# Experts' products of a gated transformer block, made in four column strips of 32 tokens

## The chip, the cores and the metric

One core of a Trainium2 chip runs the whole program. The metric is the device time of one execution, in microseconds (us); lower is better. TensorE is called PE (its weight loads PEld), VectorE DVE, ScalarE ACT, GpSimd POOL, SyncE SP.

## The reference, cut to what matters

There are 32 tiles of 128 tokens with 256 features, all in float32. Every tile goes through a small gated attention and then through a feed-forward part that is the sum of a dense MLP and of 32 chosen experts per token:

```python
# per token t: 4 heads x 8 experts, found by two top-8 searches over 128 keys each
indices = ...                                   # (tokens, 4, 8), of 4096 experts
down = down_embed[indices]; up = up_embed[indices]
w = einsum('btd,bthkd->bthk', h, down)
w = silu(w) * softmax(scores)
experts_states = einsum('bthk,bthkd->btd', w, up)
out = x + tanh(g) * (mlp(h) + experts_states)
```

## The kernel before, in words

27 of the 32 tiles are "gathered" tiles (the list `G`); 5 are "dense" tiles (`DT`), whose experts are computed by full matrix products over the whole table and are spread over several windows. A window is the work on one gathered tile and has eight segments; window `win` holds the expert work of tile `win`, while the next tile's attention, key search and index work is made beside it.

For a gathered tile, POOL fetches one table row per token and slot with an indirect DMA (line 454), 32 slots in eight groups of four; the rows go into `rows`, a ring of six groups. DVE makes the dot product of each row's first half with `h` (line 703), ACT applies silu (878), DVE multiplies by the share of the softmax (713). ACT then turns the column of weights of one slot into a 128x128 diagonal matrix by scaling the identity (`diags`, line 886; three groups of such matrices, `DIAGS`). PE multiplies each diagonal matrix with the second halves of the rows and adds up the results of all slots in the PSUM bank `ps_g` (`experts`, lines 1055 on, the product on line 1069). The rows of expert number 4095, which the gather leaves out, are treated as a slot of their own, from `last_sb` and `diag_last`; so a tile has 33 products, one more in its first group. The last product of a group counts up `rows_used`, for which POOL waits before it overwrites a ring group (`need(pool, rows_used, ...)`), ACT before it overwrites diagonal matrices, and DVE before it finishes the tile (`finish`, line 730).

Each engine has its own instruction stream, written out in a fixed order. On PE, segment by segment: `sims` of the next tile (segment 1, line 1033), `experts` of the group two back, the second half of the former tile's MLP product (`mlp_down`, line 1055) or the turn of the next tile's `h` (1025) in segment 0, small attention products (1001 to 1017), `mlp_up` (1045), `mlp_down` (1055), and then the parts of the dense tiles (1045, 1055, 1088, 1098, 1107). The MLP's second product adds into the same bank `ps_g` as the experts, with all 128 rows of output. PE works through this stream in order, so whatever `experts` takes is in front of everything behind it.

Every product of two float32 tiles appears in the trace as two records of weight load and matmul, "first" and "second" record in what follows: 27 tiles x 33 products give 1782 of each kind for line 1069. At startup `fold_keys` (line 1122) makes products whose operands have 64 rows rather than 128.

`QUAD` is 32 and `P` is 128. `ps_g` is one bank of 128 partitions x 512 float32, of which columns 0 to 255 are used here.

Of the kernel before, what the change touches and what calls it, by code (L numbers as in the profile page):

```python
# [14 lines left out]
P = 128  # L15
# [34 lines left out]
def need(eng, sem, value):  # L50

    if value > 0:
        eng.wait_ge(sem, value)
# [29 lines left out]
def gated_block(nc, x, ctx, attn_w, cols, wq, keys_t, table, last_row, wg_t, wu_t, wd_t,  # L83
                consts, iota8, CG, out):
    B, _, D = x.shape
# [8 lines left out]
    SLOTS = HEADS * TOPK  # L94
# [7 lines left out]
    DIAGS = 3  # L102
    QUAD = 32
# [91 lines left out]
    with ExitStack() as stack:  # L195
        def sb(name, shape, dt=F32):
            return stack.enter_context(nc.sbuf_tensor(name, shape, dt))

        def bank(name):
            return stack.enter_context(nc.psum_tensor(name, [P, 512], F32))  # L200
# [64 lines left out]
        diag = sb("diag", [P, DIAGS, GS, P])  # L265
        diag_last = sb("diag_last", [P, P])
# [22 lines left out]
        ps_g = bank("ps_g")  # L289
# [706 lines left out]
        def _(pe):  # L996
# [62 lines left out]
            def experts(n):  # L1059

                c, g = G[n // GROUPS], n % GROUPS
                pe.wait_ge(diag_ready, n + 1)
                if g == 0:

                    need(pe, g_finished, c.i)
                for j in range(0 if g == 0 else 1, GS + 1):
                    s = GS * g + j
                    up = last_sb[:, D:2 * D] if s == 0 else rows[:, GS * (n % RING) + j - 1, D:2 * D]
                    made = pe.matmul(ps_g[:, 0:D], diag[:, n % DIAGS, j - 1, :] if j else diag_last[:, :], up,  # L1069
                                     start=(s == 0), stop=(s == SLOTS))  # L1070
                made.then_inc(rows_used, 1)

            def turn_table(k):
# [71 lines left out]
            def window(win):  # L1145
                c = G[win] if win < windows else None
                n = G[win + 1] if win + 1 < windows else None
                for seg in range(GROUPS):
# [3 lines left out]
                    if group > 1:  # L1152
                        experts(group - 2)
# [34 lines left out]
            for win in range(windows):  # L1188
                window(win)
            experts(GROUPS * gathered_tiles - 2)  # L1190
            mlp_down(G[gathered_tiles - 1], 1)
            experts(GROUPS * gathered_tiles - 1)


# [48 lines left out]
```

## Time and profile before

| | |
|---|---|
| median of 3 runs | 1321.1 us (1320.38 to 1321.43) |
| profiled execution, its own time | 1321.23 us |
| its span, first to last instruction | 1319.4 us |
| mean granted TensorE clock | 0.972 of full speed |
| PE busy | 1146.1 us (87%) |
| PE weight loads busy | 971.2 us (74%) |
| DVE busy | 992.5 us (75%) |
| POOL busy | 919.9 us (70%) |
| ACT busy | 563.5 us (43%) |

Busy time is the union of an engine's instructions. A matmul's record lasts longer than the time after which the next may start, since matmuls are pipelined; what counts in a burst is the distance from start to start. The end of a matmul is modelled by the profiler. The span is the time from the first to the last instruction, and the execution's own time is 1.8 us longer.

### The profile page before, as it was taken

How to read it: one execution, taken by the hardware profiler on the slowest of the kernel's cores; microseconds unless marked ns; L12 is line 12 of the kernel's file. 1: busy time of each engine (PE TensorE's matmuls, PEld its weight loads, DVE VectorE, ACT ScalarE, POOL GpSimd, SP SyncE). 2: the span in 40 equal slices, each digit the busy share in tenths (PEclk: the TensorE clock that was granted, in tenths of full speed). 3: DMA queues.
4: the chain of work that ended last, by engine and by line, in shares of the span. 5: the costliest groups of instructions: out<-in, count | busy, mean ns of one | idle time of the engine just before them, and what ended most of it. 6: DMA issues, size and time to landing. Idle time of an engine off the chain costs nothing. (4 is left out here: it accounts for less than half of the span.)

```text
span 1319.4 us, 22839 instructions
## 1 busy us (share of the span) xinstructions
PE 1146.1 (87%) x6360; PEld 971.2 (74%) x6360; DVE 992.5 (75%) x5131; ACT 563.5 (43%) x1505; POOL 919.9 (70%) x876
## 2 busy tenths in 40 slices
PE   5487878899888889988888998889889997988998
PEld 4275577788767778877678887768878776877887
DVE  5877886778788867877877876897787688777653
ACT  1253344544334464433545443444643434454343
POOL 3677566677766776776677677667767766676774
PEclk9699899999999999999999999999999999999999
DMA  4333222133322122432222232322223232112232
GB/s 163 103 98 92 65 76 61 52 96 94 115 55 59 51 61 72 115 95 68 59 56 53 74 108 78 88 66 52 60 69 110 76 88 64 44 44 55 81 96 68
DMA packets 109727, 101.52 MB, mean 77 GB/s; under 512 B 47596, under 2 KB 84588, under 8 KB 109152
## 3 DMA queue, kind: packets, MB, share of 16 engines
q0 software_dynamic: 69120, 57.72, 17.3%
q1 hardware_dynamic: 40048, 42.21, 10.1%
q8 instruction: 50, 0.82, 0.3%
q14 instruction: 77, 0.63, 0.2%
q10 hardware_dynamic: 432, 0.14, 0.0%
HBM read 264.64 MB, written 4.19 MB: 204 GB/s over the span
## 5 line engine op out<-in xcount | busy, mean ns | idle before, releaser
L454 POOL DMA_INDIRECT rows<-in_table,idx x864 | 907.1, 1050 | 387.1 <-issue 264.4
L1069 PE MATMUL ps_g<-rows,diag 128*128 128x256 f32 x1728 | 427.4, 392 | 54.2 <-ACT diag L886 54.2
L886 ACT ACTIVATE diag<-consts_sb,w 128x128 f32<-128x128 f32 x864 | 275.4, 389 | 405.0 <-DVE w L713 404.9
L1069 PEld LDWEIGHTS ps_g<-rows,diag 128*128 128x128 f32 x1728 | 327.9, 196 | 123.8 <-ACT diag L886 69.2
L703 DVE CUSTOM_DVE_ANT_0 products<-h,rows 128x256 f32<-128x256 f32 x864 | 347.2, 418 | 23.1 <-DMA rows<-in_table,idx 17.4
L1033 PE MATMUL ps_sim<-wk_sb,ht_g 128*128 128x512 f32 x216 | 106.1, 637 | 22.4 <-ACT ht_g L867 11.2
L1045 PE MATMUL ps_u<-ht_g,wu_sb 128*128 128x128 f32 x864 | 110.7, 283 | 14.5 <-DVE mlp_m L721 14.5
L1045 PEld LDWEIGHTS ps_u<-ht_g,wu_sb 128*128 128x128 f32 x864 | 105.2, 199 | 15.5 <-DVE mlp_m L721 15.5
L1045 PE MATMUL ps_a<-ht_g,wg_sb 128*128 128x128 f32 x864 | 106.4, 276 | 0.0
L1045 PEld LDWEIGHTS ps_a<-ht_g,wg_sb 128*128 128x128 f32 x864 | 103.8, 192 | 2.0
L1055 PE MATMUL ps_g<-wd_sb,mlp_m 128*128 128x256 f32 x432 | 102.9, 381 | 0.0
L1033 PEld LDWEIGHTS ps_sim<-wk_sb,ht_g 128*128 128x128 f32 x216 | 41.5, 203 | 69.2 <-issue 51.5
L878 ACT ACTIVATE silu<-dots 128x5 f32<-128x5 f32 (+1 forms) x216 | 43.5, 201 | 107.1 <-DVE dots L703 104.4
L1055 PEld LDWEIGHTS ps_g<-wd_sb,mlp_m 128*128 128x128 f32 x432 | 81.3, 190 | 10.6
L713 DVE TENSOR_TENSOR w<-silu,pv 128x5 f32<-128x5 f32 (+1 forms) x216 | 35.2, 163 | 63.6 <-ACT silu L878 63.2
L1098 PE MATMUL ps_sim<-ht_d,down_t 128*128 128x128 f32 x640 | 78.6, 276 | 0.0
L1098 PEld LDWEIGHTS ps_sim<-ht_d,down_t 128*128 128x128 f32 x640 | 76.1, 192 | 1.0
L1107 PE MATMUL ps_d<-up_sb,weight_t 128*128 128x256 f32 x320 | 74.6, 381 | 0.0
L703 DVE DVE_READ_ACCUMULATOR2_ANT dots<- 128x1 f32 x864 | 71.2, 82 | 0.0
L469 DVE SCALAR_TENSOR_TENSOR sc<-sc 128x1 f32<-128x1 f32 x288 | 63.3, 220 | 8.9
L1107 PEld LDWEIGHTS ps_d<-up_sb,weight_t 128*128 128x128 f32 x320 | 60.2, 190 | 7.9
L576 DVE FIND_INDEX8 top_ix_g<-top_g,ps_sim 128x8 uint16<-128x128 f32 x216 | 58.0, 291 | 0.0
(139 smaller groups left out, 1386.0 us busy)
## 6 DMA issues: line engine op xcount, KB each, us to landing
up_sb<-in_table SPq DMA_DIRECT2D x48, 512.0 KB
rows<-in_table,idx POOLq DMA_INDIRECT x864
x_sb<-in_x SPq DMA_DIRECT2D x32, 128.0 KB, 2.3
ctx_sb<-in_ctx SPq DMA_DIRECT2D x32, 128.0 KB, 2.9
out_y<-o_sb SPq DMA_DIRECT2D x32, 128.0 KB
wg_sb<-in_wg_t SPq DMA_DIRECT2D x1, 1024.0 KB, 8.7
wu_sb<-in_wu_t SPq DMA_DIRECT2D x1, 1024.0 KB, 10.6
wd_sb<-in_wd_t SPq DMA_DIRECT2D x1, 1024.0 KB, 12.6
```

What stands on the lines that cost most here:

```text
L454: pool.indirect_dma_start(rows[:, GS * (n % RING) + j, :], None, table, bass.IndirectOffsetOnAxis(ap=idx[:, c.i % 2, GS * g + j:GS * g + j ...
L469: chain.did(dve.scalar_tensor_tensor(out=scratch, in0=y, scalar=y, in1=hv, op0=ALU.mult, op1=ALU.mult))
L576: made = dve.max_index(top_ix_of[n.dense][:, ph, :], top_of[n.dense][:, ph, :], sim(ph))
L703: made = dve.tensor_tensor_reduce(products[:, s % GS, :], h[:, c.i % 2, :], rows[:, GS * (n % RING) + s % GS, 0:D], 1.0, 0.0, ALU.mult, AL ...
L878: act.activation(silu[:, c.i % 2, a:b], dots[:, c.i % 2, a:b], ACT.Silu).then_inc(silu_ready, 1)
L886: made = act.activation(diag[:, n % DIAGS, j - 1, :] if j else diag_last[:, :], ident, ACT.Copy, scale=w[:, c.i % 2, GS * g + j:GS * g + j ...
L1033: made = pe.matmul(ps_sim[f][:, :], ht_of(n)[:, kt, :], wk_sb[:, kt, 512 * f:512 * (f + 1)], start=(kt == 0), stop=(kt == KT - 1))
L1045: made = pe.matmul(of[:, P * q:P * (q + 1)], weights_[:, kt, cols_], ht_of(n)[:, kt, :], start=(kt == 0), stop=(kt == KT - 1))
L1055: made = pe.matmul((ps_d if n.dense else ps_g)[:, 0:D], mlp_m[:, gates[key] % 2, P * q:P * (q + 1)], wd_sb[:, HC * hf + q, :], start=(n.de ...
L1069: made = pe.matmul(ps_g[:, 0:D], diag[:, n % DIAGS, j - 1, :] if j else diag_last[:, :], up, start=(s == 0), stop=(s == SLOTS))
L1098: made = pe.matmul(of[:, P * j:P * (j + 1)], down_t[:, kt, row:row + P], ht_of(d)[:, kt, :], start=(kt == 0), stop=(kt == KT - 1))
L1107: made = pe.matmul(ps_d[:, 0:D], weight_t[:, P * (XC * k + j):P * (XC * k + j + 1)], up_sb[:, k % 2, j, :], start=False, stop=(k == BLOCKS ...
```

## The change

On line 1069 the one product of 128 stationary columns becomes a loop over four strips. Strip b takes columns 32b to 32b+31 of the diagonal matrix as stationary operand and writes partitions 32b to 32b+31 of `ps_g`. The moving operand, all 128 rows and 256 columns of `up`, is the same for each strip. Nothing else is changed: the diagonal matrices are made as before, the count `rows_used` is raised by the last strip of a group's last product, and every other product keeps its form.

```diff
                     up = last_sb[:, D:2 * D] if s == 0 else rows[:, GS * (n % RING) + j - 1, D:2 * D]
-                    made = pe.matmul(ps_g[:, 0:D], diag[:, n % DIAGS, j - 1, :] if j else diag_last[:, :], up,
-                                     start=(s == 0), stop=(s == SLOTS))
+                    weight = diag[:, n % DIAGS, j - 1, :] if j else diag_last[:, :]
+                    for b in range(P // QUAD):
+                        strip = slice(QUAD * b, QUAD * (b + 1))
+                        made = pe.matmul(ps_g[strip, 0:D], weight[:, strip], up, start=(s == 0), stop=(s == SLOTS))
                 made.then_inc(rows_used, 1)
```

## Rows read from the trace of the kernel before

**Rows 1.** The page, part 1: busy us (share of the span) and instructions.
```profile
PE 1146.1 (87%) x6360; PEld 971.2 (74%) x6360; DVE 992.5 (75%) x5131; ACT 563.5 (43%) x1505; POOL 919.9 (70%) x876
```

**Rows 2.** Busy time by stretch: stretch, length, engines with counts, clock, DMA.
```profile
0.00:100.00 100.00, 64.19 (x276) 48.12 (x277) 69.11 (x351) 29.82 (x78) 61.73 (x60) 0.88 0.40 120
...
500.00:700.00 200.00, 181.48 (x1021) 155.50 (x1020) 160.83 (x846) 84.99 (x235) 145.06 (x138) 0.98 0.28 78
...
1300.00:1319.40 19.40, 15.15 (x79) 12.65 (x77) 5.97 (x27) 5.56 (x19) 5.98 (x6) 1.00 0.16 46
```

**Rows 3.** The chain of waits, 1209 to 1242 us: start, length, what.
```profile
1210.83 1.99 PE ps_g L1069 x8
1212.83 1.78 PE ps_a L1045 x16
1214.61 1.79 PE ps_u L1045 x16
1216.40 1.73 PE ps_g L1069 x8
1218.13 1.78 PE ps_sim L1098 x16
...
1239.37 3.44 PE ps_sim L1033 x8
```

**Rows 4.** Who waited for whom: us in total, times, longest.
```profile
POOL rows L454 <- PE ps_g L1069: 105.1, 74, 6.6
PE ps_g L1069 <- ACT diag L886: 55.9, 45, 2.8
PE ps_g L1069 <- DVE o_sb L730: 19.9, 16, 2.7
PE ps_sim L1033 <- ACT ht_g L867: 11.2, 9, 2.4
PE ps_sim L1033 <- ACT scored L929: 8.1, 9, 1.1
PE ps_a L1025 <- DVE h L556: 8.0, 6, 1.6
```

**Rows 5.** Busy time of line 1069 alone, whole span: PE, PEld, clock, DMA.
```profile
0.00:1319.40 1319.40, 440.89 (x1782) 336.63 (x1782) 0.97 0.28 77
```

**Rows 6.** Line 1069: durations in ns, min/median/max, first and last start.
```profile
L1069 PEld LDWEIGHTS ps_g<-rows,diag x1728: 186/190/338, 58.4 to 1316.1; 128*128 128x128 f32 x192
L1069 PE MATMUL ps_g<-rows,diag x1728: 379/379/796, 58.6 to 1316.4; 128*128 128x256 f32 x192
```

**Rows 7.** Timeline of PE and PEld, 700 to 706 us: start, length.
```profile
701.17 1.89 PE L1069 MATMUL ps_g<-rows,diag 128*128 128x256 f32 x8
...
704.90 1.95 PE L1045 MATMUL ps_u<-ht_g,wu_sb 128*128 128x128 f32 x16
...
701.06 1.60 PEld L1069 LDWEIGHTS ps_g<-rows,diag 128*128 128x128 f32 x8
```

**Rows 8.** Timeline of PEld at 1004 us: two weight loads that wait for nothing.
```profile
1004.24 0.30 PEld L1033 LDWEIGHTS ps_sim<-wk_sb,ht_g 128*128 128x128 f32 x2
```

**Rows 9.** Timeline of PE at startup, from 128-row to 64-row operands.
```profile
11.95 0.58 PE L1017 MATMUL ps_p<-sc,consts_sb 128*128 128x1 f32 x2 [0.76 <-DVE sc L523]
12.47 3.77 PE L1122 MATMUL ps_sim<-weight_t 64*128 64x128 f32 x16
```

**Rows 10.** Timeline of POOL at 1297 us: two gathers in a row.
```profile
1296.25 1.00 POOL L454 DMA_INDIRECT rows<-in_table,idx  x1 [0.30 <-issue]
...
1297.56 0.99 POOL L454 DMA_INDIRECT rows<-in_table,idx  x1 [0.30 <-issue]
```

**Rows 11.** The page, part 3: queues that carry instructions, packets, MB, share.
```profile
q8 instruction: 50, 0.82, 0.3%
q14 instruction: 77, 0.63, 0.2%
```

## The prediction

> **What bounds the kernel now.** I read the busy shares first: PE is busy 1146.1 of 1319.4 us, more than any other engine [rows 1]. The stretches say the same of the middle of the run: PE 181 of 200 us, DVE 161, POOL 145 between 500 and 700 us, and the granted clock is 0.98, that is the 2.4 GHz level [rows 2]. The 173.3 us in which PE is not busy are 35.8 in the first 100 us, 4.3 in the last 19.4 us, and 133.2 between. The chain of waits shows what a full stretch looks like: one PE burst ends where the next begins, with nothing between [rows 3]. POOL is the second candidate. It issues a gather every 1.3 us [rows 10], 864 of them, so 1123 us, and it also waits 105.1 us for the experts' products to free a ring group [rows 4]. So both engines are near full, and more time on PE goes into the end time nearly one for one; less time on PE would soon be caught by POOL.
>
> **What one product costs.** Line 1069 has 1782 matmul records [rows 5], two for each of 891 products. A burst of eight lasts 1.89 us and one record 379 ns [rows 6, 7], so records start (1.89 - 0.379)/7 = 0.216 us apart; eight make the 1.73 us of the chain [rows 3]. All together: 1782 x 0.216 = 385 us. Weight loads are hidden beside this: eight starting in 1.60 - 0.19 = 1.41 us keep step with the matmuls [rows 7]. The distance is twice that of the 128-column records, (1.95 - 0.28)/15 = 0.111 us [rows 7]: it goes with the columns of the moving operand, and these stay 256 in every strip.
>
> **The change part by part.** It removes 1782 records and adds 7128, each with all 256 moving columns and only 32 stationary ones. Everything hangs on how far records of different strips run side by side. No row shows two matmuls streaming at once, since all of them use all 128 output columns. The bounds from rows: one after the other, 7128 x 0.216 = 1540 us, which is 1155 more; four at a time, 7128 x 0.054 = 385 us, nothing more. An even gain below nothing in streaming has no source, since the moving operand is as long as before.
>
> I choose between them by the order of the records. A product's two records follow each other on the same strip of the array: strip 0 first, strip 0 second, strip 1 first, and so on. The second record of strip 0 must wait 0.216 us for the first, as it does now. What stands behind it in PE's stream starts no earlier than it does. Strip 1's first record can then run beside strip 0's second, but strip 1's second must wait again. So each strip costs one distance of 0.216 us, a product 4 x 0.216 = 0.864 us against 0.432 us now, and 891 x 0.432 = 385 us are added. This takes it that strips do overlap; it is the middle of the two bounds in ratio (a record per 0.108 us).
>
> Issue: a pair of load and matmul every 0.111 us is what the 128-column bursts show [rows 7], and there the streaming sets it, so PE can issue at least that fast. If it could issue no faster, the strips would take 7128 x 0.111 = 791 us, 406 more: the same answer as pairing. The instructions' bytes grow too: 5346 more pairs on 1.45 MB that took 0.5% of the DMA engines [rows 11]; tripled, still under 2%, so nothing.
>
> Change of form: PE passes from full-width products to strips and back in each of 27 x 8 = 216 groups, 432 changes. If at each the pipe must empty, the cost is what a record lasts beyond the next one's start, 0.379 - 0.216 = 0.163 us; if the next weights also load only then, 0.190 us more [rows 6]. So 0 to 0.353 us, 0 to 152 us in all. The only change of form in the trace, from 128-row to 64-row operands, shows no gap: the 64-row burst starts at 12.47 us while the record before lasts till 12.53 us [rows 9]; but whether it is a like case is open. I take the middle value, 0.163 us x 432 = 70 us. The Trainium skill, TensorEngine Tiling (Array Packing), section Tiling Modes, says that changing the mode, unlike changing the strip, drains TensorE; by that the term stands between 70 and 152 us, by the 64-row rows it would be 0.
>
> What hides it: nothing in the middle of the run, where PE is the bound. Behind `experts` on PE stand `mlp_down`, `turn_h`, the attention products and the dense tiles' parts; all come later by its length, and with them POOL (by `rows_used`), ACT's diagonals and DVE's finish. They then have slack, which removes most of PE's own waits: the 55.9 us for diagonals go, because ACT and DVE get a group's work done while PE is still on the group before. What stays are round trips that begin on PE itself: 19.9 (finish), 11.2 (turned h), 8.1 (scores) and 8.0 us (h), about 47 [rows 4], and the start and the end, 35.8 + 4.3 = 40 us [rows 2].
>
> The sum: 1146.1 + 385 + 70 + 40 + 47 = 1688 us of span, and 1.8 us around it (1321.23 - 1319.4) gives 1690. The profiled execution is 0.1 us above the median of the runs, so nothing is to be corrected.
>
> **The rivals.**
> *Serial.* Strips do not overlap at all; each record takes 0.216 us. For it: every row has records one behind the other, also where a product of 64 rows leaves half of the array empty, (3.77 - 0.43)/15 = 0.223 us in the slow first stretch [rows 9], no shorter for it. Against it: those records all use the same part of the array, so they had nothing to run beside. 1146 + 1155 + 70 + 40 + 47 + 2 = 2460 us; with no cost for the changes 2390, with the full one 2540.
>
> *Overlap with bare weight loads.* As in the forecast, but the next strip's weights can load only once the strip before has turned to its second record. Two loads that wait for nothing take 0.30 us, one 0.19, so 128 columns stream in 0.11 us after 0.08 us of start [rows 6, 8]; 32 columns then take about 0.108 us. A strip costs 0.216 + 0.108 = 0.324 us, a product 1.296, and 891 x (1.296 - 0.432) = 770 us are added: about 2075 us. Against it: loads run ahead of matmuls now [rows 7].
>
> *Full overlap, changes of form paid.* All four strips stream at once, and both records of a strip queue without holding back the next strip. Then only the 0 to 152 us of the changes are added, 70 in the middle: 1390 us. It needs a pair issued every 0.054 us; each 0.01 us more costs 7128 x 0.01 = 71 us. The Trainium skill, TensorE: Matmul & The Clock Gate, Part 3, states that strips of columns run at once, some 4 ns apart, and that matmuls start and end in program order. By the first half this rival holds; by both halves together, two records on one strip force the pairing of my forecast.
>
> *Not slower.* The same overlap, and the changes cost nothing either, as the 64-row rows suggest. The first weight load of a burst that waited for diagonals is shorter by 0.08 us; 45 such waits [rows 4] give back at most 3.6 us. Result 1318 to 1321 us. It decides only if the pair's issue is at or below 0.054 us and the change of form is free at once; POOL's 1123 us of gathers keep any gain small.
>
> That the change doesn't do what it says (four instructions merged to one) has nothing for it: four outputs with own weights are four instructions.
>
> **How the numbers follow.** Paired overlap (or an issue limit near 0.11 us) 0.38, about 1620 to 1770 by the cost of the changes; serial 0.30; bare weight loads 0.13; full overlap with changes paid 0.13; not slower 0.06. The likeliest gives 1690 us. The range leaves out the two last cases, except for their upper edge (an issue of 0.07 us adds 114 us), and the topmost values of the serial one: 1430 to 2500 us. A difference under 0.2% can't be told from none here. Of the last case's 0.06 I give 0.02 to faster and 0.04 to same; slower has 0.94.
>
> **What would show it.** In a strip burst the mean distance of matmul starts tells the case: 0.108 us (paired), 0.216 (serial), 0.162 (bare loads), 0.054 (full). A gap ahead of each strip burst and behind it, where the stream before ran without one, is the change of form. PE's share should rise well above 90% in the middle, the wait of POOL for `ps_g` from 105.1 us to several hundred, and PE's wait for ACT's diagonals should nearly go. DVE, ACT and POOL busy times stay as they are. I am wrong on the size if starts are not 0.108 us apart, and on the direction if they are 0.054 us apart with no gaps around. A granted clock under 0.9 in the middle would be a cost that I have not counted.

## The result

The changed kernel takes 1355.4 us (median of 3 runs, 1353.6 to 1356.9) against 1321.1 us: 1.026 times as long, 95% interval 1.0237 to 1.0283. It is slower, as forecast, but by 34 us and not by the 370 us of the forecast, and it lies below the range of 1430 to 2500 us. The strips run four at a time, which the forecast had taken as a rival with a chance of 0.13.

First the page after, its busy times and the group of the experts' matmuls; the last line is the same group before:

```profile
span 1355.0 us, 33531 instructions
...
PE 1209.2 (89%) x11706; PEld 848.6 (63%) x11706; DVE 993.3 (73%) x5131; ACT 564.6 (42%) x1505; POOL 913.4 (67%) x876
...
L1072 PE MATMUL ps_g<-rows,diag 128*32 128x256 f32 x6912 | 433.1, 392 | 40.1 <-ACT diag L886 39.9
...
L1069 PE MATMUL ps_g<-rows,diag 128*128 128x256 f32 x1728 | 427.4, 392 | 54.2 <-ACT diag L886 54.2
```

There are four times as many records, and yet line 1072 is busy 433.1 us where line 1069 was busy 427.4 us before. The whole of PE went from 1146.1 us [rows 1] to 1209.2 us, 63 us more; only some 6 of these lie in the strips' own group. DVE and ACT did not change.

The chain of waits in a full stretch shows where the rest is; columns are start, length, what:

```profile
1244.06 1.98 PE ps_a L1045 x16
1246.04 1.79 PE ps_u L1045 x16
1247.83 1.86 PE ps_g L1072 x32
1249.69 1.98 PE ps_sim L1100 x16
1251.67 1.86 PE ps_g L1072 x32
...
1259.17 1.92 PE ps_g L1055 x8
```

A strip burst takes 1.86 us where the full-width burst took 1.73, and the burst right behind it takes 1.98 where it took 1.78 [rows 3]. The burst of `ps_u`, which stands behind another full-width burst, is unchanged at 1.79 us. So 0.13 us is lost going into strips and 0.20 us coming out, 0.33 us each time PE passes into strips and back. The kernel has 216 groups, but not 216 such passages, since 18 groups follow directly on the group before:

```profile
1233.91 1.93 PE L1072 MATMUL ps_g<-rows,diag 128*32 128x256 f32 x32
1236.55 0.64 PE L1072 MATMUL ps_g<-last_sb,diag_last 128*32 128x256 f32 x8 [0.70 <-DVE o_sb L730]
1236.98 1.94 PE L1072 MATMUL ps_g<-rows,diag 128*32 128x256 f32 x32
```

The trace has 198 runs of strip records, 180 of one group and 18 of two. So 198 x 0.33 = 65 us, and PE's busy time rose by 63. The forecast's middle term for the changes of form (70 us) had counted 216.

What happens at a change can be read from the weight loads (PEld). First two lines of the kernel before, where the load for the next burst starts 0.21 us ahead of its matmul, then the way into strips and the way out of them in the changed kernel:

```profile
1217.75 0.74 PEld L1098 LDWEIGHTS ps_sim<-ht_d,down_t 128*128 128x128 f32 x5
1217.96 0.61 PE L1098 MATMUL ps_sim<-ht_d,down_t 128*128 128x128 f32 x4
...
1247.76 1.45 PEld L1072 LDWEIGHTS ps_g<-rows,diag 128*32 128x32 f32 x32
1247.76 1.93 PE L1072 MATMUL ps_g<-rows,diag 128*32 128x256 f32 x32
...
1249.62 0.97 PEld L1100 LDWEIGHTS ps_sim<-ht_d,down_t 128*128 128x128 f32 x8 [0.41 <-issue]
1249.62 1.05 PE L1100 MATMUL ps_sim<-ht_d,down_t 128*128 128x128 f32 x7
```

At a change of form the next weights are not loaded ahead: load and matmul start together. So it is at all 353 changes behind the first 100 us at which PE had not waited; the load starts at most 3 ns ahead of its matmul. How much of the 0.33 us comes from this late load no run takes apart.

The span rose by only 35.6 us, because PE's time without work fell from 173.3 to 145.8 us: 63.1 - 27.5 = 35.6. The waits show part of that slack:

```profile
POOL rows L454 <- PE ps_g L1072: 141.5, 79, 6.7
...
PE ps_g L1072 <- ACT diag L886: 41.5, 28, 2.5
...
PE ps_g L1072 <- DVE o_sb L730: 20.0, 16, 2.7
```

PE's wait for the diagonal matrices fell from 55.9 to 41.5 us, POOL's wait for PE rose from 105.1 to 141.5 us, and the round trip through the finished tile stayed at 20 us [rows 4].

### The profile page after: what moved, and what is told of

Its sections match the earlier page's. It is cut to its first block and busy times, and to the rows that moved or that the text cites. A ratio compares the mean times of both kernels' runs of the same rounds, so it can differ in the third digit from the quotient of the medians.

```text
span 1355.0 us, 33531 instructions
## 1 busy us (share of the span) xinstructions
PE 1209.2 (89%) x11706; PEld 848.6 (63%) x11706; DVE 993.3 (73%) x5131; ACT 564.6 (42%) x1505; POOL 913.4 (67%) x876
## 5 line engine op out<-in xcount | busy, mean ns | idle before, releaser
L1072 PE MATMUL ps_g<-rows,diag 128*32 128x256 f32 x6912 | 433.1, 392 | 40.1 <-ACT diag L886 39.9
L1072 PEld LDWEIGHTS ps_g<-rows,diag 128*32 128x32 f32 x6912 | 213.3, 112 | 218.7 <-ACT diag L886 54.7
L1045 PE MATMUL ps_a<-ht_g,wg_sb 128*128 128x128 f32 x864 | 109.3, 280 | 0.0
L1055 PE MATMUL ps_g<-wd_sb,mlp_m 128*128 128x256 f32 x432 | 107.4, 391 | 0.0
L1055 PEld LDWEIGHTS ps_g<-wd_sb,mlp_m 128*128 128x128 f32 x432 | 77.8, 190 | 26.1 <-issue 17.7
L1109 PE MATMUL ps_d<-up_sb,weight_t 128*128 128x256 f32 x320 | 77.6, 391 | 0.0
L895 ACT ACTIVATE mlp_m<-ps_a 128x512 f32<-128x512 f32 x64 | 37.7, 589 | 53.9 <-PE ps_a L1045 53.8
```

The costliest lines, as they stand in the source:

```text
L895: act.activation(mlp_m[:, gates[key] % 2, :], ps_a[:, :], ACT.Silu).then_inc(a_taken, 1)
L1045: made = pe.matmul(of[:, P * q:P * (q + 1)], weights_[:, kt, cols_], ht_of(n)[:, kt, :], start=(kt == 0), stop=(kt == KT - 1))
L1055: made = pe.matmul((ps_d if n.dense else ps_g)[:, 0:D], mlp_m[:, gates[key] % 2, P * q:P * (q + 1)], wd_sb[:, HC * hf + q, :], start=(n.de ...
L1072: made = pe.matmul(ps_g[strip, 0:D], weight[:, strip], up, start=(s == 0), stop=(s == SLOTS))
L1109: made = pe.matmul(ps_d[:, 0:D], weight_t[:, P * (XC * k + j):P * (XC * k + j + 1)], up_sb[:, k % 2, j, :], start=False, stop=(k == BLOCKS ...
```

## The experiments

### Only the last product of a group in strips

```diff
+                    if j < GS:
+                        made = pe.matmul(ps_g[:, 0:D], weight, up, start=(s == 0), stop=(s == SLOTS))
+                        continue
                     for b in range(P // QUAD):
```

> Only the last product of each group of experts (216 of 891) is made in four strips, the others at full width. Both kernels so far: 1321 us at full width, 1355 us all in strips; a group's burst takes 1.86 us against 1.73, and the burst behind it 1.98 against 1.78. Theory A (the cost is the change between full width and strips): each group still has one change into strips and one out, so the time stays at 1355 us (1348 to 1358), and the burst behind still takes 1.98 us. Theory B (the cost goes with the number of strip products, by issue or by their weight loads): only a quarter of the products pays, so 34 x 0.24 = 8 us more than before, 1329 us.

Measured: 1360.4 us, ratio 1.029 (1.0267 to 1.0319). From its chain of waits:

```profile
1244.45 0.57 PE ps_g L1075 x8
1245.02 1.98 PE ps_a L1045 x16
```

One strip product takes 0.57 us instead of 0.43, and the burst behind it 1.98 us. With a quarter of the strip products the cost is the whole of it. Theory B is out. Theory A's range ended at 1358 us, 2 us too low: here every group ends in strips and begins again at full width, so all 216 groups pass in and out, 18 more than in the changed kernel. PE's busy time, 1211.5 us, is 65.4 us above before, 0.30 us a passage.

### Strips and full width by turns

```diff
+                    if j % 2 == 0:
+                        made = pe.matmul(ps_g[:, 0:D], weight, up, start=(s == 0), stop=(s == SLOTS))
+                        continue
                     for b in range(P // QUAD):
```

> In each group the products of slots 1 and 3 are made in strips, those of slots 2 and 4 (and of the first group's extra slot) at full width: half of the products in strips, but two changes into strips and two out per group instead of one each. Theory A (cost of the change of form): twice the changes. A change in and one out cost 0.13 + 0.20 us, so PE gets 216 x 0.33 = 71 us more work than with all in strips; the end time shows half of that or all of it as PE gets fuller: 1390 to 1425 us, a group's burst 2.1 to 2.2 us. Theory B (cost goes with the number of strip products): half of 34 us, 1338 us.

Measured: 1406.4 us, ratio 1.064 (1.0613 to 1.0667), inside what theory A gave. From the page and the chain:

```profile
PE 1279.7 (91%) x8952; PEld 852.3 (61%) x8952; DVE 993.4 (71%) x5131; ACT 566.0 (40%) x1505; POOL 918.3 (65%) x876
```
```profile
1285.32 0.63 PE ps_g L1071 x2
1285.95 1.78 PE ps_a L1045 x16
1287.73 1.79 PE ps_u L1045 x16
1289.52 0.57 PE ps_g L1075 x8
1290.09 0.63 PE ps_g L1071 x2
```

The product behind the strips now pays the way out: two full-width records take 0.63 us instead of 0.43, and the burst behind the group is back at 1.78 us, since the group ends at full width. A group takes 2 x (0.57 + 0.63) = 2.40 us, more than the 2.1 to 2.2 us I had written, which left out half of the changes. PE's busy time is 133.6 us above before for 432 pairs of changes, 0.31 us a pair, against 63 us for 198 pairs, 0.32 us, in the changed kernel. The end time went up 34 us for the first 198 pairs and 51 us for the 234 more: as PE fills up, less of each is absorbed.

### Every matmul in strips

```diff
+            def strips(to, weight, moving, start, stop):
+                for b in range(P // QUAD):
+                    strip = slice(QUAD * b, QUAD * (b + 1))
+                    made = pe.matmul(to[strip, :], weight[:, strip], moving, start=start, stop=stop)
+                return made
```

All calls of `pe.matmul` go through this function; the transposes stay at full width.

> Every matmul of the kernel that isn't a transpose is made in four strips, so that PE changes form only around the transposes (27 + 5 turned tiles and 8 table blocks) instead of around all 216 groups. Theory A (cost of the change of form): under a fifth of the changes is left, so the time comes back to 1321 to 1332 us, and the bursts behind the experts take 1.78 us again. Theory B (cost goes with the number of strip products): nearly four times as many strip products of all lengths, so 1355 us plus some 60 to 100 us. A third possibility is that the 128-column products, whose records start 0.111 us apart, are then bound by issue, at 4 pairs in 0.111 us: their bursts of 16 would be longer than 1.95 us.

Measured: 1315.5 us, ratio 0.9962 (0.994 to 0.9984), below the 1321 to 1332 us of theory A. Since the interval came close to 1, it was run again:

> The kernel with every matmul but the transposes in four strips once more, with more rounds, since it was 0.4% faster than the kernel before, with an interval that just leaves out no difference. If that was real, the ratio is again 0.994 to 0.998; if it was spread between executions (1310 to 1324 us then), the ratio's interval holds 1.

Measured again: 1318.5 us, ratio 0.9981 (0.9964 to 0.9997); a hair above the 0.998 I had set as the upper end, but again below 1. From the chain of the second run:

```profile
1209.07 1.93 PE ps_g L1000 x32
1211.00 1.75 PE ps_a L1000 x64
1212.75 1.75 PE ps_u L1000 x64
1214.50 1.73 PE ps_g L1000 x32
1216.22 1.75 PE ps_sim L1000 x64
```

Here the experts' products are the same strips as in the changed kernel, and with strips before and behind them they take 1.73 us, exactly the full-width time. That takes away the change of form alone, and the 0.33 us with it. Sixty-four records of 128 moving columns take 1.75 us, no longer than 16 at full width (1.78 [rows 3]), so PE can issue a load and a matmul every 1.75/64 = 0.027 us or faster; issue is no limit for the 256-column strips. The burst that has waited (1.93 us) is 0.06 us shorter than the 1.99 us of before [rows 3]; that, and the 128-column bursts that are 0.03 us shorter, are where I see the small gain, without having isolated it. PE's busy time in this second run is 1129.7 us against 1146.1.

### The transposes too

Here the transposes are made with the identity as moving operand, in four strips, so that behind the startup PE never changes form.

> As the kernel with every matmul in four strips, but the transposes, too, are made as matmuls with the identity in four strips, so that no change of form at all is left. With the transposes left at full width it was 1315.5 us against 1320.8. Each of 32 turned tiles and 8 table blocks stood between two changes; a pair of changes cost 0.33 us of PE, so at most 40 x 0.33 = 13 us of PE work goes, while each transpose becomes two records instead of one, which adds (64 + 64) x 0.108 = 14 us. Theory A: no difference to the former, 1312 to 1318 us. If the transposes' changes cost more than the others', it is faster than 1312.

Measured: 1321.2 us, ratio 1.0006 (0.9988 to 1.0023): no difference from before, and not the 1312 to 1318 us of theory A. PE was busy 1144.5 us, 9 to 15 us more than with the transposes at full width (1135.6 and 1129.7). A transpose is one record, a float32 matmul two; that they cost more than the changes of form saved fits the sign, but I did not measure the two apart.

### All products of a strip in a row

The forecast's own reason for pairing was that the stream waits at a strip that is still busy. This order puts it to the test.

```diff
-                for j in range(0 if g == 0 else 1, GS + 1):
...
-                    for b in range(P // QUAD):
-                        strip = slice(QUAD * b, QUAD * (b + 1))
+                for b in range(P // QUAD):
+                    strip = slice(QUAD * b, QUAD * (b + 1))
+                    for j in range(0 if g == 0 else 1, GS + 1):
```

> The same strip products in another order: all four or five products of strip 0 first, then those of strip 1, and so on. Theory C (each strip of the array has a queue of its own, so records of one strip don't hold back those of the next): the time stays at 1355 us. Theory D (matmuls start in the order of the stream, and the two records of each product are put so that the four strips' first records come together): here 8 records of one strip follow each other, so a group takes 4 x 8 x 0.216 = 6.9 us, less a little overlap where strips meet, and the kernel 1146 + 1155 + some 90 = about 2350 to 2450 us.

Measured: 1860.0 us, ratio 1.406 (1.4019 to 1.4107): neither of the two. A burst takes 4.52 us. Busy time of `ps_g` in six stretches of one distance each, from the start of such a burst; the numbers in brackets are the records that touch the stretch, matmuls and then weight loads:

```profile
909.45:909.72 0.27, 0.23 (x1) 0.14 (x2) 0.00 (x0) 0.00 (x0) 1.00 0.27 76
909.72:909.94 0.22, 0.22 (x2) 0.11 (x1) 0.00 (x0) 0.00 (x0) 1.00 0.43 159
909.94:910.15 0.21, 0.21 (x2) 0.11 (x1) 0.00 (x0) 0.00 (x0) 1.00 0.15 49
910.15:910.37 0.22, 0.22 (x2) 0.11 (x1) 0.00 (x0) 0.00 (x0) 1.00 0.00 0
910.37:910.59 0.22, 0.22 (x3) 0.14 (x3) 0.00 (x0) 0.00 (x0) 1.00 0.00 0
910.59:910.80 0.21, 0.21 (x4) 0.14 (x2) 0.00 (x0) 0.00 (x0) 1.00 0.03 0
```

A record lasts into the stretch behind its own, so x2 means one new record per distance: four distances long only one strip works. In the fifth, when strip 0's fifth record starts, a second strip joins. Strip 0 has eight records, so three of them (6, 7, 8) still have to start while strip 1's first already runs. The stream had gone past them: they stand in a queue at the strip. Three stretches of the changed kernel, from the start of a strip burst:

```profile
706.46:706.60 0.14, 0.13 (x4) 0.13 (x8) 0.00 (x0) 0.00 (x0) 1.00 0.05 1
706.60:706.80 0.20, 0.20 (x8) 0.11 (x8) 0.00 (x0) 0.00 (x0) 1.00 0.85 195
706.80:707.02 0.22, 0.22 (x12) 0.13 (x8) 0.00 (x0) 0.00 (x0) 1.00 0.32 103
```

Four records start at once, and four more in every distance. With room for one running record and three waiting ones, strip b of the reordered burst starts at b x 0.89 us, the last at 2.68, and its eight records and the way into strips take 8 x 0.216 + 0.13 = 1.86 us: 4.54 us, against 4.52 measured. The room of four is read off this one picture, so I made two forecasts from it.

### By twos and by threes

```diff
+                for at in range(0, len(slots), 2):
+                    for b in range(P // QUAD):
+                        for j in slots[at:at + 2]:
```

The kernel by threes has 3 in place of both 2s.

> Strip products by twos: strip 0 of two slots, then strip 1 of the same two, and so on, so that four records of one strip follow each other before the next strip's first. With all of a group's products of a strip in a row (eight records) the trace showed strip 1's first record starting at 0.894 us, just behind strip 0's fifth at 0.888, and ahead of strip 0's sixth. Theory C (a short queue at each strip: about one record running and three waiting, and the stream goes on as soon as the strip can take the record): four records fit, so the four strips start together, a burst takes 1.86 us and the kernel stays at 1355 us (1350 to 1362). Theory D (records start in the order of the stream): the strips follow each other by three distances of 0.216 us, so about 3.2 us per pair of slots and 6.5 us a group, some 2200 us. Theory E (overlap is lost in proportion to how many records of one strip follow each other): between 1.86 and 4.5 us a burst, some 1500 to 1600 us.

Measured: 1358.5 us, ratio 1.029 (1.0272 to 1.0302).

> Strip products by threes (and the one or two left over behind them): six records of one strip follow each other. Theory C with room for four records at a strip: strip 1's first record starts right after strip 0's third, at 0.46 us, so the last strip starts at 1.37 us and ends its six at 2.7 us; the fourth product of that strip ends at 3.1 us. A burst takes 3.0 to 3.2 us against 1.86, so 216 x 1.2 = 260 us more of PE work: 1590 to 1620 us. Theory D: over 2200 us. If the room were two records, strips would start 0.9 us apart and the burst would take over 4 us.

Measured: 1583.1 us, ratio 1.199 (1.1968 to 1.2003). The first line is from the chain by twos; the second is the busy time of `ps_g` in the first 0.11 us of a burst by twos, matmuls and then loads; the other two are from the chain by threes:

```profile
1248.88 1.90 PE ps_g L1074 x32
...
900.09:900.20 0.11, 0.10 (x4) 0.10 (x8) 0.00 (x0) 0.00 (x0) 1.00 0.04 1
```
```profile
1445.11 3.23 PE ps_g L1074 x32
1448.34 1.98 PE ps_sim L1102 x16
```

Four records of one strip in a row cost 0.04 us a burst (1.90 against 1.86), six cost 1.37 us. Theories D and E are out, and the room of four at each strip foretold the three-slot burst to 0.03 us of its range's end (3.23 against 3.0 to 3.2) and its kernel time to 7 us (1583 against 1590 to 1620, a little below because part was absorbed). One rival is left by the reordered burst: a single room for three waiting records that all strips share. Then, by twos, strip 0's second to fourth record would fill it and strip 2 could not start for another two distances (0.43 us). But four records start within the first 0.11 us, so the room is each strip's own.

### Two strips of 64 columns

> Two strips of 64 columns instead of four of 32. Theory A (the change of form costs, whatever the strips' width; strips overlap): the time is that of the four strips, 1350 to 1358 us, the burst behind takes 1.98 us. Rival: the cost comes with the number of strips to be started or emptied; then two cost about half of four, 1337 us.

Measured: 1356.4 us, ratio 1.028 (1.0251 to 1.03); single executions went from 1351.7 to 1357.2 us. From its chain of waits:

```profile
1242.39 1.88 PE ps_g L1072 x16
1244.27 1.98 PE ps_sim L1100 x16
```

Two strips cost what four cost, 1.88 us against 1.86 for the burst and 1.98 for the one behind: it is the change, not the count.

### 32x32 blocks

Three kernels ask what the number of rows does. In the first, the diagonal matrices are kept as 128 x 32 numbers and strip b uses rows 32b to 32b+31 only:

```diff
-                        made = pe.matmul(ps_g[strip, 0:D], weight[:, strip], up, ...)
+                        made = pe.matmul(ps_g[strip, 0:D], weight[strip, :], up[strip, :], ...)
```

> The diagonal matrices are kept as their four 32x32 blocks (128 x 32 numbers instead of 128 x 128), and strip b multiplies its block with rows 32b to 32b+31 alone; the rest of the strip's products was with zeros. ACT's scaling of one slot gets shorter (128 x 32 instead of 128 x 128 at 389 ns; expected some 220 ns), the moving operand has 32 rows but still 256 columns. Theory A (the change of form costs, and the number of rows does not matter): a burst still takes 1.86 us and the one behind it 1.98 us, so the time is near that of the four column strips, 1345 to 1357 us, a few us less since the diagonals come 0.6 us earlier for each group and PE waits for them 28 times. Rival: fewer rows make the records shorter or the change cheaper: 1320 us or less.

Measured: 1332.2 us, ratio 1.0086 (1.0073 to 1.0098). The group of ACT's diagonals, from its page:

```profile
L888 ACT ACTIVATE diag<-ident_blocks,w 128x32 f32<-128x32 f32 x864 | 205.9, 309 | 397.1 <-DVE w L715 396.2
```

A quarter of the columns takes 309 ns instead of 389, not the 220 I had guessed, and still the kernel is 23 us faster than the changed one, more than I had given theory A (1345 to 1357 us).

> The diagonal matrices are made at full size as in the changed kernel (389 ns each on ACT), but strip b multiplies only rows 32b to 32b+31 of them with the same rows of the moving operand; what is left out are products with zeros. The kernel with both this and the small diagonal matrices took 1332.2 us against 1355.4 us. Theory F (the gain came from ACT, whose diagonals were 0.08 us shorter each, 69 us of ACT in all): here the time is 1350 to 1358 us. Theory G (it came from the 32-row records on PE): here it is 1330 to 1338 us.

Measured: 1351.4 us, ratio 1.025 (1.0225 to 1.0274). With 32 rows and the diagonals at full size most of the gain is gone; theory F holds for some 19 of the 23 us. The 4 us that are left are about the spread of the executions. The 19 us go with the size of the diagonals, since the two kernels differ in nothing else but four small scalings at the start. By what path they arise is shown in part: PE's wait for diagonals was 41.5 (changed), 41.7 (32 rows) and 33.7 us (blocks), which is 8 us of the 19.

> Every matmul that isn't a transpose in four column strips, and the experts' strips with 32x32 blocks and 32 moving rows. Around the experts the width of the strips (32 columns) now stays, the number of rows changes (128 to 32 and back). Theory H (only a change of the column width costs; rows as at startup, where 64-row products started with no gap): no cost is left, and the gain of the blocks comes on top of 1315.5 us: 1292 to 1312 us. Theory I (a change of the rows costs as much): again 0.33 us a group around the experts, 1325 to 1340 us, and bursts of 1.86 and 1.98 us.

Measured: 1324.3 us, ratio 1.0037 (1.0022 to 1.0053), just under theory I's range. From its chain of waits:

```profile
1242.98 1.86 PE ps_g L1084 x32
1244.84 1.88 PE ps_a L1006 x64
1246.72 1.75 PE ps_u L1006 x64
1248.47 1.86 PE ps_g L1084 x32
1250.33 1.88 PE ps_sim L1006 x64
```

The width is 32 columns throughout and only the rows change. It costs 1.86 - 1.73 = 0.13 us in and 1.88 - 1.75 = 0.13 us out (theory I had 1.98 for the burst behind). Theory H, for which I had only the 64-row burst of the startup, is wrong: a change of the rows is a change of form too. It took back what the shorter diagonals had brought.

## Why the prediction was wrong

**What bounds the kernel** held in the main. PE gained work and the end time followed, by 35.6 of 63 us; the rest went into slack. The "nearly one for one" that I wrote was too much: even with the second set of changes it was 51 us for 70.5 us more of PE.

**What one product costs** held: 0.216 us between records, for 32, 64 or 128 columns of output.

**The order of the records** is the step that failed, and with it 385 us of the sum. I wrote that what stands behind a waiting record in PE's stream starts no earlier than it does. The reordered bursts show the opposite: each strip takes four records, one running and three waiting, and the stream goes on to the next strip. Two records of a product fit easily, so a product's four strips run fully side by side. A product then takes 0.432 us (1.73 us for four, in the kernel all in strips) and not the 0.864 us of the forecast. My bounds, 385 and 1540 us, did hold the truth, at the lower one; choosing the middle by ratio was a guess with a mechanism behind it that no row had tested.

The Trainium skill, TensorE: Matmul & The Clock Gate, Part 3, states both that strips of columns run at once and that matmuls start in program order. The trace agrees with the first: four strip records start within the first 0.14 us of a burst. With the second, the reordered kernel's rows don't agree: its burst of 4.5 us can't come from starts in program order. In that order a strip's eight records start one distance apart before any of the next strip, whose first alone could start beside the eighth, so the burst would take at least 29 x 0.216 = 6.3 us (the 6.9 us of my expectation left out this overlap). Here the measurement decides.

**Issue** held as a term of nothing: a pair every 0.027 us is possible, half of the 0.054 us needed. The 0.111 us in the forecast was the streaming time and only a bound, as it said.

**Change of form**: 70 us forecast, 0.33 us x 198 = 65 us by the chain and 63 us in PE's busy time. The middle value came close in sum, and in part by luck: it stood for an emptying pipe alone, at 0.163 us each way, with a count of 216 instead of 198. The runs have 0.13 and 0.20 us, and the weights do load only at the change, for which the forecast had set its upper value, 0.353 us each way. The reason against a cost was wrong: I had read the 64-row burst of the startup, which begins before the record ahead of it ends [rows 9], as a change without a gap. The changed kernel's timeline shows the same picture where 0.2 us is surely lost:

```profile
700.99 1.94 PE L1072 MATMUL ps_g<-rows,diag 128*32 128x256 f32 x32
702.86 1.99 PE L1055 MATMUL ps_d<-wd_sb,mlp_m 128*128 128x256 f32 x8
```

The strips' last record lasts to 702.93, beyond the next burst's start, although that start is late. Overlapping records say nothing of a gap; only distances from start to start do. The Trainium skill, TensorEngine Tiling (Array Packing), Tiling Modes, says that a change of mode drains TensorE and a change of tile alone does not. The runs agree that the one costs (0.33 us in and out) and the other does not (1.73 us for the experts' strips among other strips), and the last of the block kernels shows it for a change of rows as well (0.13 us each way); that the cost is an emptying of the engine they don't show.

**What hides it.** I had let PE's other waits fall from 133 to 47 us only for the case with much more PE work; for full overlap I had added all of the 70 us and let nothing fall (1390 us). With 28 us of slack used up it is 1355 us. So the right rival was sized 35 us too high: 28 us by this term, 7 us because PE's work grew by 63 us and not by 70.

**Chances and range.** Slower had 0.94 and came. The range left out full overlap with its 0.13. The chance hung on one property of the chip that no row of the kernel before could show: whether two records that follow each other on one strip hold back the next strip. I had only an argument for it; the range would have had to begin below 1355 us.

## What to carry to other kernels

Strips of output columns (or blocks of rows and columns) run side by side on TensorE at no extra streaming cost when no more than four records of one strip follow each other, so two float32 products (two in a row 1.86 us a burst, four 1.90, six 3.23); take the strip as the innermost loop. Each passage between forms costs about 0.3 us in and out together, for four strips of 32 columns, for two of 64 and for 32x32 blocks behind full width alike, so put work of one form together, or make all of it in strips: that was the one version here that beat both kernels, at 1315.5 and 1318.5 us, by 0.2 to 0.4%. Judge what a full engine loses by distances from start to start, and don't expect the end time to show all of a small loss where the engine still waits: here, with PE idle 13% of the time, it showed 35.6 of 63 us.

## What was not expected of the hardware

- Each strip holds four records, one running and three waiting, and records of different strips start out of program order (bursts of 4.52, 3.23 and 1.90 us with eight, six and four records of a strip in a row).
- At a change of form the weight load starts together with its matmul, within 3 ns where PE had not waited; between two bursts of full width in the kernel before it was up to 0.21 us ahead.
- The way out of strips (0.20 us) costs more than the way in (0.13 us) when the width changes; with a change of rows alone both are 0.13 us.
- ACT's 0.08 us per diagonal matrix (309 against 389 ns) was worth 19 us of the kernel. Each group's four scalings stand between DVE's weights and PE's products; PE's waits for them show 8 of the 19 us, the rest is not traced.
- Where the gain of the version in strips comes from is argued from bursts that are 0.03 to 0.06 us shorter, not isolated.
